# Layer 0 of a five-layer graph network: block one-hots of two bins in one VectorE operation, pair innermost

### Which function is being tuned?

```python
def conv(h, W, b):                       # three times, relu after the first two
    m = jnp.concatenate([h[dst], h[src], edge_attr], axis=1) @ W + b
    return jax.ops.segment_sum(m, dst, num_segments=n_nodes)
def _gcn_conv(x, W, b, src, dst, norm, n_nodes):   # two times, relu between
    h = x @ W
    msgs = h[src] * norm[:, None]
    out = jax.ops.segment_sum(msgs, dst, num_segments=n_nodes)
    return out + b
x = _layernorm(x + conv_layers(x))
x = _layernorm(x + gcn_layers(x))
```

### What was edited?

Two block one-hots are made by one `tensor_tensor` that compares a doubled counter with the two bins' block numbers, into a ring of three pairs with the two bins interleaved; TensorE then reads a bin with a step of two elements. The block numbers are kept in FP16 instead of FP32. The counter `count_16`, used in decoding and in the other one-hots of the later layers, becomes a view with a step of two.

```diff
-    RING = 6
+    RING = 3
...
-        iota_x = sb("iota_x", [P, COLUMNS], FP16)
+        iota_two = sb("iota_two", [P, COLUMNS, 2], FP16)
...
-        count_16 = iota_x[:, 0:WINDOW]
+        count_16 = iota_two[:, 0:WINDOW, 0]
...
-        ring = build[:, lane_words:lane_words + ring_words].bitcast(BF16).rearrange("p (r c) -> p r c", r=RING)
+        ring = build[:, lane_words:lane_words + ring_words].bitcast(BF16).rearrange(
+            "p (r c j) -> p r c j", r=RING, j=2)
...
-                    next_step(dve.tensor_copy(x_f[d % 2], x_i))
+                    next_step(dve.tensor_copy(x_h[d % 2], x_i))
...
-                def hot_bin(t, i):
+                def hot_pair(t, i):
 
                     d, v = divmod(t, CHUNKS)
-                    b = v * PER_WINDOW + i
-                    number = t * PER_WINDOW + i
-                    slot = number % RING
-                    reach(dve, S["bin_done"], number - RING + 1)
-                    dve.tensor_scalar(ring[:, slot, :], iota_x[:, :], x_f[d % 2][:, b:b + 1], None,
+                    b = v * PER_WINDOW + 2 * i
+                    number = t * PER_WINDOW // 2 + i
+                    reach(dve, S["bin_done"], (number - RING + 1) * 2)
+                    dve.tensor_tensor(ring[:, number % RING, :, :], iota_two[:, :, :],
+                                      x_h[d % 2][:, b:b + 2].unsqueeze(1).to_broadcast((P, COLUMNS, 2)),
                                       ALU.is_equal).then_inc(S["bin_hot"], 1)
 
                 def four_bins(t, i):
                     if t < BUILT:
                         hot_lanes(t, i)
-                        for j in range(LANE_BINS):
-                            hot_bin(t, LANE_BINS * i + j)
+                        for j in range(LANE_BINS // 2):
+                            hot_pair(t, LANE_BINS // 2 * i + j)
...
-                    pe.wait_ge(S["bin_hot"], number + 1)
+                    pe.wait_ge(S["bin_hot"], pair + 1)
                     pe.matmul(pair_bank[pair % 2][:, number % 2, 0:COLUMNS],
                               lane_ring[:, number // LANE_BINS % LANE_RING, lane // 2, :, lane % 2],
-                              ring[:, slot, :], start=True, stop=True).then_inc(S["bin_done"], 1)
+                              ring[:, pair % RING, :, number % 2], start=True, stop=True).then_inc(S["bin_done"], 1)
```

More of the change, by code:

```diff
@@ L232, in bass_gnn_resnorm @@
         lane_words = LANE_RING * LANE_BINS * P // 2
-        ring_words = RING * COLUMNS // 2
+        ring_words = RING * COLUMNS
         lane_ring = build[:, 0:lane_words].bitcast(BF16).rearrange(
             "p (r h w j) -> p r h w j", r=LANE_RING, h=LANE_BINS // 2, j=2)
-        ring = build[:, lane_words:lane_words + ring_words].bitcast(BF16).rearrange("p (r c) -> p r c", r=RING)
+        ring = build[:, lane_words:lane_words + ring_words].bitcast(BF16).rearrange(
+            "p (r c j) -> p r c j", r=RING, j=2)
         at = lane_words + ring_words
-        outside, lane_and_x, x_f0, x_f1 = (build[:, at + n * BINS:at + (n + 1) * BINS] for n in range(4))
+        outside, lane_and_x = (build[:, at + n * BINS:at + (n + 1) * BINS] for n in range(2))
         key_i = bin_i = outside.bitcast(I32)
         x_i = lane_i = lane_and_x.bitcast(I32)
-        x_f = (x_f0, x_f1)
-        at += 4 * BINS
+        at += 2 * BINS
         lane_h = [build[:, at + n * BINS // 2:at + (n + 1) * BINS // 2].bitcast(BF16) for n in range(2)]
+        at += BINS
+        x_h = [build[:, at + n * BINS // 2:at + (n + 1) * BINS // 2].bitcast(FP16) for n in range(2)]
         at += BINS
@@ L1003, in _ @@
             dve.wait_ge(S["const_i"], 1)
-            dve.tensor_copy(iota_x[:, :], count_i[:, 0:COLUMNS]).then_inc(S["const"], 1)
+            dve.tensor_copy(iota_two[:, :, :], count_i[:, 0:COLUMNS].unsqueeze(2).to_broadcast((P, COLUMNS, 2))
+                            ).then_inc(S["const"], 1)
             dve.wait_ge(S["const_i"], 2)
```

### Where does the old version spend its time?

The page is one execution under the profiler, slowest core; times in us unless marked ns, Lnnn a source line. Parts: engine busy times, 40 slices in busy tenths (PEclk is TensorE's granted clock), DMA queues, the critical chain, the costliest instruction groups (busy, mean ns, idle before and its releaser), DMA issues.

```text
span 4299.9 us, 78064 instructions
## 1 busy us (share of the span) xinstructions
PE 4051.5 (94%) x29419; PEld 2055.6 (48%) x29420; DVE 2109.7 (49%) x5385; ACT 1216.1 (28%) x1924; POOL 2758.5 (64%) x2739
## 2 busy tenths in 40 slices
PE   1499999999999999999999999999999999999999
PEld 0244444444444445555555555554555545545554
DVE  5588888888888412222214544543223322333333
ACT  1677777777777400000001111100000000000000
POOL 0376666666665147777737777763777774777775
PEclk7799999999999999999999999999999999999999
DMA  4466666666666787777797777778777779777775
GB/s 59 116 202 215 203 218 205 206 214 204 215 209 208 211 239 214 217 214 213 213 254 216 217 214 218 218 229 241 209 219 214 222 210 260 217 204 223 214 215 172
DMA packets 1001715, 901.04 MB, mean 210 GB/s; under 512 B 271634, under 2 KB 945498, under 8 KB 1001243
## 3 DMA queue, kind: packets, MB, share of 16 engines
q1 hardware_dynamic: 870586, 741.41, 57.2%
q0 software_dynamic: 74880, 115.33, 10.4%
q10 hardware_dynamic: 55874, 39.22, 3.2%
HBM read 742.60 MB, written 153.10 MB: 208 GB/s over the span
## 4 chain that ended last, share of the span: by engine, by line
PE 69%; POOL 12%; issue 6%; DVE 5%; DMA 4%; ACT 1%; SPq 1%; ACTq 0%; DVEq 0%; POOLq 0%
PE dense_sum L1789 18%; PE pair L1789 13%; POOL row_parts L695 11%; PE dense_sum L1820 11%; PE pair L1780 8%; PE pair L1820 7%; PE window L1598 2%; PE window L1604 2%; PE conv L1695 1%; DVE work L1478 1%; PE conv L1698 1%; DMA index_held<-in_src_dram 1%; DMA row_parts<-table_b,index_held 1%; PE pair L1604 1%; PE window L1609 1%
## 5 line engine op out<-in xcount | busy, mean ns | idle before, releaser
L1789 PE MATMUL dense_sum<-counts,parts 128*128 128x448 fp8e4 x5880 | 1378.5, 354 | 8.5 <-DMA counts<-matrix 6.0
L695 POOL DMA_INDIRECT row_parts<-table_a,index_held x928 | 966.2, 1041 | 487.5 <-issue 342.6
L695 POOL DMA_INDIRECT row_parts<-table_b,index_held x928 | 957.2, 1031 | 433.8 <-issue 380.3
L954 ACT CAST counts<-pair 128x784 fp8e4<-128x784 f32 x1120 | 883.6, 814 | 267.5 <-PE pair L1780 241.3
L1789 PEld LDWEIGHTS dense_sum<-counts,parts 128*128 128x128 bf16 x5880 | 555.5, 98 | 525.7 <-issue 78.8
L1789 PE MATMUL pair<-counts,parts 128*128 128x448 fp8e4 x3920 | 790.1, 353 | 0.0
L1478 DVE TENSOR_SCALAR work<-iota_x,work 128x392 bf16<-128x392 f16 x2240 | 644.0, 340 | 149.8 <-PE pair L1780 147.1
L1780 PE MATMUL pair<-work 128*128 128x392 bf16 x2240 | 655.0, 335 | 29.8 <-ACT counts L954 16.2
L1820 PE MATMUL dense_sum<-counts,parts 128*64 128x448 fp8e4 x5880 | 665.5, 359 | 0.0
L744 POOL DMA_INDIRECT row_parts<-table_x,index_held x464 | 531.1, 1145 | 126.8 <-issue 121.0
L1789 PEld LDWEIGHTS pair<-counts,parts 128*128 128x128 bf16 x3920 | 363.9, 98 | 385.2 <-issue 69.3
(11 more groups left out here) (203 smaller groups left out, 2737.4 us busy)
## 6 DMA issues: line engine op xcount, KB each, us to landing
counts<-matrix SPq DMA_DIRECT2D x700, 784.0 KB
matrix<-counts SPq DMA_DIRECT2D x140, 784.0 KB
row_parts<-table_a,index_held POOLq DMA_INDIRECT x928
row_parts<-table_b,index_held POOLq DMA_INDIRECT x928
work<-deg_dram ACTq DMA_DIRECT2D x56, 224.0 KB
work<-dinv_dram ACTq DMA_DIRECT2D x56, 224.0 KB
edge_in<-in_edge_attr_dram SPq DMA_DIRECT2D x195, 64.0 KB
table_a<-turned_parts SPq DMA_DIRECT2D x56, 168.0 KB
```

What stands on the lines that cost most here:

```text
L695: pool.indirect_dma_start(out=row_parts[:, k, j, :], out_offset=None, in_=tables[layer], in_offset=bass.IndirectOffsetOnAxis(ap=of_tile(j) ...
L954: act.copy(to[:, :, :, i, :], pair_bank[number % 2][:, :, 0:COLUMNS].rearrange("p i (b c) -> p i b c", c=SPAN), saturate=False).then_inc(S ...
L1789: pe.matmul(dense_of(layer, batch), parts[:, c * CHUNK + i, 0:2 * D], counts_of(slot, i), start=first, stop=False)
```

### How long did it take before?

| | |
|---|---|
| time before, median of three | 4308.05 us |
| the profiled execution's own time | 4301.71 us |
| its span | 4299.9 us |
| PE busy | 4051.5 us (94%) |
| DVE busy | 2109.7 us (49%) |
| ACT busy | 1216.1 us (28%) |
| POOL busy | 2758.5 us (64%) |

### What did the forecast say?

VectorE was taken to bound layer 0's first ten positions and TensorE the rest of that layer; 7 us at the start and 9 us later made 16 us off 4308, or 4292 us, range 4266 to 4314.

### What happened to the run time?

New time over old: 1.0548, so slower.

The changed kernel takes 4543.09 us (median of three, 4541.35 to 4547.38) against 4308.05 us: 235 us or 5.5% slower, ratio 1.0548 (95% interval 1.0524 to 1.0572). All of it is lost in layer 0, which ends near 1720 us of the span where it had ended near 1475. The layers behind it take as long as before: 2821 us of span after that point against 2825 us.

A forecast was written before the change was run, and what follows sets the result against it.

The forecast's parts named there:

- The length of the new operation: Layer 0, VectorE: the compare on 784 elements priced at about 561 ns, from 422 ns for 512 elements and 684 for 1024.
- what it saves: Layer 0, VectorE: about 121 ns a pair, 0.97 us a position of eight pairs, 135 us over 140 positions.
- The rival that was named: Layer 0: mixed FP16/BF16 operation near 900 ns a pair, VectorE the limit at 9.2 us a position, about 4390 us; slower 0.13.
- Little of that is on the path: Layer 0: of the 135 us of VectorE time saved, only 16 us were counted as shortening the kernel.
- The 7 us at the start: Layer 0's first ten positions, about 165 to 243 us, VectorE-limited: up to 9.7 us, counted as 7 since ScalarE partly limits.
- 9 us later: Layer 0 after the start: most of TensorE's 8.6 us of block one-hot waits plus some short hidden stalls, 9 us together.
- A read with a step of two should cost nothing: Layer 0, TensorE: the stepped read adds no time, since layer 0 reads its other one-hots so already.

### Why was the prediction wrong?

The prediction was 4292 us, 16 us faster; the kernel took 4543.09 us, 235 us slower. The main cause is contention between VectorE and GpSimd. The new compare reads two tensors from SBUF, and while VectorE ran such operations back to back, GpSimd's subtracts, which read SBUF, were kept waiting: the first subtract per unit of edges (of two that split the edge attributes into BF16 parts) rose from 707 to 1756 ns. GpSimd works in order, so the gathers behind it came late, and they were held in the same stretches themselves (1382 ns in the mean instead of 1145, one of them 4.94 us). TensorE, which sets the pace, waited 149.1 us for gathered rows where it had waited 4.7. Three runs show it. With the two-input compare undone, and with it the FP16 block numbers and the doubled counter that serve it, the kernel took 4333.16 us. With the compare kept and GpSimd's two subtracts left out it took 4313.47 us, against 4287.94 us for the kernel before with the same left out. With the subtracts replaced by fills that read nothing, no fill in the place of the first subtract took over 236 ns in the middle of layer 0, beside subtracts of up to 5484 ns in the changed kernel, and the kernel took 4372.47 us. What was left of the loss there is again TensorE's wait for gathered rows, 48.3 us, behind gathers of 1529 ns in the mean.

The Trainium skill, "SBUF — State Buffer", section "SBUF: two separate sides", says that VectorE and GpSimd share a pair of SBUF ports as an exclusive lock, and that a VectorE operation with two SBUF inputs takes it against a GpSimd operation that reads SBUF. This case's runs agree: subtracts that read were held for up to 5.5 us, fills that only write took 208 to 236 ns. A held subtract waited for more than one VectorE operation, though: one lasted 5.15 us, through ten of them with two SBUF inputs.

Step by step:

- **The length of the new operation: right; what it saves: mis-sized.** 561 ns were estimated from two neighbours of the same layout; it took 569 ns in the changed kernel. But the 121 ns that a pair was to save, 135 us in all, set this against two old compares at 341 ns each, and compares that follow each other overlap. The row that the price was read from had 545.8 us of busy time for 1894 old compares, or 288 ns each. By busy time the compares of the whole kernel fell from 644.0 to 609.7 us, 34 us less, and with GpSimd's subtracts left out of both kernels from 599.2 to 596.3 us, so that next to nothing was saved.
- **The rival that was named, about 900 ns for the operation: did not happen.** The slowdown came another way. Its time of 4390 us did not follow from its 9.2 us a position either, since a position of 16 bins took 9.4 us in the middle of layer 0 before (1870 bins from 300 to 1400 us).
- **"Little of that is on the path": right for VectorE's time, and the failed step all the same.** The sum counted what the change takes from VectorE, and treated GpSimd, 132 of 200 us busy, as untouched; 210 of the 235 us came with the two-input compare, by what it did to GpSimd: its first subtract took 1756 ns instead of 707. For the bins of a position, VectorE's operations with two SBUF inputs grew from four of 422 ns to these and eight of 569 ns, or from 1.7 of 9.4 us to 6.2 of 11.2 us. No term stood for what that does to the engine beside it. The trace of before held the hint: its first subtracts had a minimum of 394 ns and a mean of 707, so that they were already held up now and then.
- **The 7 us at the start and 9 us later: not seen.** With GpSimd's subtracts left out of both kernels the changed one was still 25.5 us slower, 11.0 us of it in two waits for gathered rows. In the start, from 165 to 225 us, TensorE ran 135 bin matmuls in it against 137, and VectorE was busy 57.2 of 60 us against 58.0: with no VectorE time saved there was nothing to pass on. A gain of a few us under the cost of the ring is not excluded.
- **The ring of three pairs: missed.** The prediction had no term for it. Alone, with the old compare and the old read, it made the kernel 0.48% slower (4324.75 us), since TensorE has to wait for two bins and VectorE for two free slots: 24.2 us of TensorE's waits for block one-hots against 10.1.
- **"A read with a step of two should cost nothing": small, not settled.** A bin's matmul took 338 ns with the stepped read and 332 without; in the whole time the two kernels overlap (ratios 1.0053 and 1.0048).

The sum of the parts: about 26 us remain when the compare is undone, some 21 of them the ring's, and 4543 less 4333, or 210 us, come with the two-input compare. The subtracts say the same: leaving them out is worth 230 us in the changed kernel and 19 in the one before, 211 us less. Of TensorE's added waits the rows show 149.1 less 4.7 us for gathered rows and 24.3 less 1.9 us for subtracts, 167 us together. From 240 us to the end of layer 0 TensorE was idle for 189.0 us instead of 27.0, and busy for 1291.0 instead of 1208.0. The longer busy time goes with the granted clock (0.94 to 0.97 in the middle of layer 0 against 1.00) and with the stepped read; these two were not separated.

### What carries over to other kernels?

When VectorE work is moved from single-input to two-input operations on SBUF, look at what GpSimd reads from SBUF in the same stretch, even if GpSimd has idle time: price the wait of its chain, not only the engine that became faster. A mean far above the minimum of one and the same GpSimd operation is the sign of it in the trace. Price short operations that follow each other by the busy time of their row over its count, here 288 ns, and not by the mean of one, here 341. When buffers are merged into pairs of the same total size, add a term for the later start and the later release.

### What did the runs show of the hardware that was not expected?

- GpSimd did not get its turn between two VectorE operations: one subtract of some 0.4 us lasted 5.15 us, through a chain of VectorE operations nearly all of which read two SBUF tensors. A gather that takes 0.95 us lasted 4.94 us in the same way.
- The contention was lopsided with the new operation. It took 557 ns in the mean without the subtracts and 571 ns with them (300 to 1400 us), while the first subtract went from 670 ns in the kernel before to 1733 ns. The old single-input compare gave more way: 321 ns without the subtracts, 341 with them.
- GpSimd's fills of the same tile took about 210 ns beside the same VectorE operations: they, which only write, were not held up.
